# A graph network's two segment sums: fewer edge tiles summed by counting, more by gathering

**Profile.** The page is one execution under the profiler, slowest core; times in us unless marked ns, Lnnn a source line. Parts: engine busy times, 40 slices in busy tenths (PEclk is TensorE's granted clock), DMA queues, the critical chain, the costliest instruction groups (busy, mean ns, idle before and its releaser), DMA issues. The chain is left out here.

```text
span 4603.8 us, 92402 instructions
## 1 busy us (share of the span) xinstructions
PE 3699.6 (80%) x31231; PEld 2945.4 (64%) x31231; DVE 2751.1 (60%) x6955; ACT 2222.2 (48%) x5687; POOL 3163.1 (69%) x3030
## 2 busy tenths in 40 slices
PE   4879999998888778996888687776877868878656
PEld 2545555555466665565778677776876768867546
DVE  8847766663122223553222667867878778687786
ACT  2767877775200002861111365664766657656410
POOL 4756777774277777751477777777777777777473
PEclk9999999998598999995555677877878778787776
DMA  2435555555299995000222344443444434444331
GB/s 83 184 124 212 213 227 228 213 217 176 91 394 378 365 364 206 13 10 27 68 59 58 85 109 104 111 113 89 125 108 109 109 92 124 109 104 114 75 98 50
DMA packets 324618, 660.29 MB, mean 143 GB/s; under 512 B 124556, under 2 KB 208454, under 8 KB 316232
## 3 DMA queue, kind: packets, MB, share of 16 engines
q1 hardware_dynamic: 230246, 581.33, 35.1%
q0 software_dynamic: 92160, 74.67, 9.7%
q10 hardware_dynamic: 1896, 0.12, 0.0%
HBM read 393.69 MB, written 262.14 MB: 142 GB/s over the span
## 5 line engine op out<-in xcount | busy, mean ns | idle before, releaser
L1667 POOL DMA_INDIRECT gath<-fs_scratch,src_idx x1568 | 1603.2, 1022 | 570.2 <-issue 465.3
L688 POOL DMA_INDIRECT gath<-in_x,src_idx x720 | 759.8, 1055 | 321.4 <-issue 270.2
L1716 PE MATMUL ps_e<-fdw,scratch 128*128 128x66 f32 x3136 | 769.2, 336 | 259.1 <-issue 156.8
L1796 ACT ACTIVATE scratch<-scratch,bias,weight 128x32 f32<-128x32 f32 x2608 | 931.3, 404 | 78.4 <-DVE bias L1869 78.3
L736 ACT ACTIVATE scratch<-sum_x_ps_c 128x800 bf16<-128x800 f32 x932 | 755.4, 837 | 249.2 <-PE sum_x_ps_c L755 240.3
L1716 PEld LDWEIGHTS ps_e<-fdw,scratch 128*128 128x128 f32 x3136 | 624.0, 247 | 304.6 <-issue 287.4
L1718 PE MATMUL ps_e<-gath,ident 128*128 128x66 f32 x3136 | 764.4, 334 | 0.0
L688 POOL DMA_INDIRECT gath<-y_scratch,src_idx x592 | 609.5, 1030 | 192.4 <-issue 179.5
L1718 PEld LDWEIGHTS ps_e<-gath,ident 128*128 128x128 f32 x3136 | 630.5, 249 | 0.0
L1779 ACT ACTIVATE scratch<-ps_o 128x512 f32<-128x512 f32 x394 | 224.2, 595 | 831.5 <-PE ps_o L1703 826.1
L819 DVE TENSOR_SCALAR e_tab<-scratch 128x800 bf16<-128x800 f16 (+3 forms) x976 | 470.4, 482 | 127.4 <-PE sum_x_ps_c L755 115.6
(11 more groups left out here) (274 smaller groups left out, 5072.8 us busy)
## 6 DMA issues: line engine op xcount, KB each, us to landing
count_scratch<-scratch SPq DMA_DIRECT2D x60, 3200.0 KB
scratch<-count_scratch SPq DMA_DIRECT2D x240, 800.0 KB
en_scratch<-gath SPq DMA_DIRECT2D x196, 264.0 KB
scratch<-en_scratch SPq DMA_DIRECT2D x196, 264.0 KB
scratch<-in_edge_attr_2x SPq DMA_DIRECT2D x390, 128.0 KB
gath<-fs_scratch,src_idx POOLq DMA_INDIRECT x1568
fdw<-fd_scratch SPq DMA_DIRECT2D x392, 33.0 KB
gath<-in_x,src_idx POOLq DMA_INDIRECT x720
```

The lines of the kernel that those rows point to most:

```text
L688: pool.indirect_dma_start(out=gath[:, s, t, 0:F], out_offset=None, in_=table_dram, in_offset=bass.IndirectOffsetOnAxis(ap=src_idx[:, g, k: ...
L1667: pool.indirect_dma_start(out=gath[:, s, t, :], out_offset=None, in_=fs_dram, in_offset=bass.IndirectOffsetOnAxis(ap=src_idx[:, g, k:k + 1 ...
L1716: pe.matmul(ps_e[g][:, k, 0:ROW], oht[:, s % 2, g * K + k, :], fdw[:, s, g, :], start=True, stop=False)
L1796: e = act.activation(rows, rows, ACT.Exp, bias=bias[:, q, i:i + 1], scale=weight[:, q, i:i + 1], accum_out=total[:, q, i:i + 1] if i < K * ...
```

**Old kernel.**

| | before |
|---|---|
| median of 3 runs | 4609.27 us (4605.23 to 4610.72) |
| profiled execution | 4605.99 us, span 4603.8 us |
| busy: TensorE matmul / VectorE / ScalarE / GpSimd | 3699.6 / 2751.1 / 2222.2 / 3163.1 us |
| gathers of the first pass (L688, table `in_x`) | 720, first and last start 77.9 and 1099.5 us |
| gathers of the second pass (L688, table `y_scratch`) | 592, first and last start 1243.3 and 2032.0 us |
| count matrices stored (`count_scratch<-scratch`) | 60 of 3200.0 KB |
| count matrices read (`scratch<-count_scratch`) | 240 of 800.0 KB |
| counted units copied out by ScalarE (L736) | 932 in the first pass, 256 in the second |

**Reference program.**

```python
def sage_conv(x, edge_index, W_l, b_l, W_r, num_segments):
    src, dst = (edge_index[0], edge_index[1])
    agg = jax.ops.segment_sum(x[src], dst, num_segments=num_segments)
    return agg @ W_l.T + b_l + x @ W_r.T
...
h = sage_conv(x, edge_index, W_l_in, b_l_in, W_r_in, n)
h = jax.nn.relu(h)
out = sage_conv(h, edge_index, W_l_out, b_l_out, W_r_out, n)
...
edge_index = jnp.stack([src, dst])
x = _layernorm(x + _L0_gnn_ref(x, edge_index, ...), axis=-1)
x = _layernorm(x + _L1_gnn_ref(x, edge_attr3_2x32, src, dst, ...), axis=-1)
```

**Modification.** It shortens the last class of counted tiles from 184 to 56 and the share of the first pass from 848 to 712. Worked out from the classes: the first pass counts 700 units in place of 932, stores 45 blocks in place of 60, and gathers 856 tiles in place of 720. The second pass reads 45 blocks in place of 60, counts 136 tiles in 232 units in place of 128 in 256, and gathers 720 tiles in place of 592. The weights by which gathered tiles are spread become 2 for a quarter that is read and 1 for a unit, in place of 2350 and 900. A further wait of TensorE covers the PSUM bank that the last block read and the first block counted share when the number of blocks read is odd.

```diff
-CLASSES = ((4, 224, 32, 4), (8, 288, 16, 4), (12, 280, 10, 4), (16, 184, 8, 4))
-FIRST_TILES = 848
+CLASSES = ((4, 224, 32, 4), (8, 288, 16, 4), (12, 280, 10, 4), (16, 56, 8, 4))
+FIRST_TILES = 712
...
-        self.weight = [2350.0] * (QUARTERS * read)
+        self.weight = [2.0] * (QUARTERS * read)
...
-            self.weight.append(900.0)
+            self.weight.append(1.0)
...
-                                if b > read:
+                                if b > read or b and b == read and read % 2:
                                     pe.wait_ge(summed_up, b)
                                 elif b >= 2:
                                     pe.wait_ge(summed_up, b - 1)
```

**Forecast.** GpSimd's gathers were taken to set the pace of both passes: +171 us (second) and +133 (first) make +304, less about 14 for slow gathers, so +290. Predicted 4900 us, 8 times in 10 between 4830 and 4965.

**Effect.** The edit cost 6.4% of the run time.

| | before | after |
|---|---|---|
| median, 8 runs each | 4602.22 us (4587.33 to 4610.72) | 4895.2 us (4889.88 to 4904.09) |
| ratio | | 1.064, 95% interval 1.0624 to 1.0657 |
| span of the profiled execution | 4603.8 us | 4899.4 us |
| granted clock, mean of the span | 0.816 | 0.779 |

The changed kernel is slower by 293 us, 6.4%.

What follows compares the result with a forecast made beforehand.

Steps and rivals of the forecast that it cites:

- The pace: Both passes: GpSimd's gathers set it, start to start 1.335 us apart in the second, 1.350 without waits in the first.
- The second pass: Gathers of the second pass: 128 added at 1.335 us each, +171 us.
- The first: Gathers of the first pass: 136 added at 1.350 us, +184, less 51 us of early waits, +133 us.
- all 51 us in which GpSimd waited for TensorE: First pass: GpSimd's early waits for TensorE, which a thinner counting stream should end, taking off 51 us.
- Slow gathers: Both passes: with VectorE and DMA load thinner, some come nearer the 944 ns median, about -14 us.
- What was taken away: Counted units, stored blocks and block reads removed from both passes: work beside the gathers or turning into slack, no saving counted.
- TensorE's clock: Both passes: if TensorE, idle more often, were granted its lower clock, the cost would exceed +290 us.
- The strongest way to the other side: Gather spacing is back-pressure from count-matrix transfers, falling under 1.148 us; at 1.11 us about 4550 us; faster given 0.03.

**Why the prediction was right.**

**The main cause.** The prediction was 4900 us, 290 more; measured were 4895.2. The kernel became 293 us slower (4602.22 to 4895.2) because the change moves 264 tile sums from counting to gathering, and gathers were already GpSimd's back-to-back work in both passes. With the gathers added alone, the counting left as it was, the kernel took 4945.6 us, 347 more, 1.32 us for each gather. With the counting reduced alone, the number of gathers left as it was, it took 4560.7 us, 37.5 less than the 4598.2 measured beside it. The sum of the two, +310, is close to the change's +293; beside the added gathers the reduced counting is worth somewhat more, about 50 us (4945.6 to 4895.2).

**The pace.** The prediction read one gather of the second pass as 1.335 us, the start-to-start distance, not the 0.944 us that one is busy. That was right: after the change the distance is 949.4 / 719 = 1.320 us in the second pass and 1158.4 / 855 = 1.355 in the first (before: 1.335 and 1.421). The 0.3 us gap behind each gather is part of its price though GpSimd isn't counted as busy in it.

**The second pass**, forecast at +171 us: +160.7 from first to last gather. **The first**, forecast at +133: +136.8 from first to last gather. The prediction had assumed that all 51 us in which GpSimd waited for TensorE would end; 37 did (51.2 to 14.1). Before 400 us 46.0 us became 4.4, but 9.1 came up between 400 and 600. The stretch behind the last gather, for which nothing was forecast, shortened by 7.

**Slow gathers**, forecast to shrink by 14 us in all: by mean durations they shrank by (1055 - 1037) x 856 + (1030 - 1015) x 720 ns = 26 us. The cause named, a thinner counting stream, is not shown for all of it. Setting the timelines of GpSimd and VectorE in the kernel before side by side, from 400 to 1100 us, the 123 gathers that overlap VectorE's one-hot for a slot of gathered tiles (line 808) took 1.214 us in the mean and the other 399 took 0.983; after, from 400 to 1235 us, the figures are 1.214 and 0.971. So most of the excess over the median comes with the gathers themselves, since each slot of eight needs one such one-hot. What points to the counting is the 12 ns on the others and a few very long gathers: two alone, of 9.53 and 3.36 us, make up 11 of the 26 us, and the longest gather took 9.5, 5.6 and 6.3 us in the three kernels with the old counting and 3.7 in the three with the new. The one of 9.53 us (from 159.97 us) stands beside VectorE's instructions for counting, which follow one another there without a pause from 161.5 to 169.4 us. This is agreement in time; no run isolates it.

**Luck in the sum.** At the old distances 264 gathers are 354 us. The prediction took off 51 for waits, 14 too much, and 14 for slow gathers, 12 too little. The two errors cancel, so that the total came within a few us is in part luck; the pace of a gather, which carries it, is not.

**What was taken away was worth little**, as forecast ("beside the gathers"). TensorE was busy 193 of 200 us in the first pass before, which invites the reading that it sets the pace; but GpSimd waited for it only 51.2 us in that pass. After the change it is TensorE that waits, 226.1 us for gathers of the first pass in place of 21.7 and 253.4 in place of 93.5 in the second. There the counting's saving went: it became idle time of TensorE.

**TensorE's clock.** The profile grants TensorE 0.91 in the stretch from 400 to 600 us, where it is busy 162 us of 200, in place of 1.00 at 193 of 200. The prediction feared a cost here. None shows in the passes: GpSimd waits less for TensorE than before, and with the thinner counting and the old number of gathers the clock is likewise granted at 0.92 from 400 to 600 us and the kernel is faster than before.

**The strongest way to the other side**, that transfers of count matrices hold the gathers up, is refuted by the trace: at a DMA share of 0.09, where nothing is read or stored for counting, 150 gathers still take 200 us. (The 1.148 us that the prediction named there can only be a distance from start to start; one gather is busy 0.94.)

**The new weights** do nothing that can be measured: with the old ones in the changed kernel 4889.8 us.

**What the prediction did not see** is that the kernel before stood near a balance. With 264 gathers fewer and the counting untouched it took 4526.1 us, only 72 less (0.27 us a gather), and GpSimd waited 181.9 us for TensorE in the first pass and 103.6 in the second. Around that point a gather added costs 1.32 us and one removed gives 0.27: two engines finish at about the same time, and the change loads GpSimd, which had nearly no idle time beside its issue gaps, and relieves TensorE.

**What to carry to other kernels.**

When work can be split between two engines, look for the one whose instructions wait for nothing but their own issue gap, and price what is moved to it by start-to-start distance; what is moved off the other engine is worth about the time that the first one waits for it (here 37.5 us gained with 52 waited before, and about 50 with 35 waited beside the added gathers), not the time that it kept the other engine busy. A high busy share doesn't tell which of the two sets the pace: TensorE, at 193 of 200 us, had the fuller row and was not it. A slope measured by adding work must not be used for taking work away: at a balance they differ, here 1.32 to 0.27 us.

**What the hardware showed.**

A gather of 128 rows costs GpSimd 0.94 us at the median plus a gap of 0.30, and the pace is nearly the same whether the DMA engines are busy 9% (150 gathers in 200 us) or 84% (176 in 230 us), so it isn't the load of the DMA engines that sets it. The Trainium skill, "DMA: Bandwidth & Descriptors", section "Anatomy of one DMA — SWDGE (gpsimd) path" (a DMA issued from GpSimd), calls descriptor generation "small, variable" beside a fixed cost of about 2 us that is mostly completion. For a stream of gathers in flight the trace of this case shows the issuing side as the limit, 1.245 us at the median. No run here splits the 0.94 us further or shows what fills the gap.

Gathers beside VectorE's one-hot (line 808: fp32, two inputs, 1.23 us) are slower: in the second pass after the change 159 that overlap one took 1.216 us in the mean, the 561 others 0.956. The Trainium skill, "GPSIMD Engine Reference", section Key points, says that GpSimd shares its SBUF interfaces with VectorE and contends with instructions that have two SBUF inputs. The trace agrees, with 0.26 us a gather; a kernel without that one-hot was not tried, so the link is shown only by their standing at the same time.
